# Finer weighing steps, router rows and gates copied by ScalarE, and router work spread over the dilated turn, in a four-layer attention kernel

### What is the reference?

```python
# softmax attention (L2): S = 784 tokens an image, 8 heads of 16
scores = jnp.einsum('bhqd,bhkd->bhqk', Qh, Kh) / jnp.sqrt(Dh)
attn = jax.nn.softmax(scores, axis=-1)
ctx = jnp.einsum('bhqk,bhkd->bhqd', attn, Vh)
# router with one pick (L2)
logits = xt @ Ws + bs
prob_max, routes = jnp.max(softmax(logits), -1), jnp.argmax(softmax(logits), -1)
# dilated attention (L3): 16 heads of 8, segments of 256, 512 (rate 2) and the rest (rate 4)
s = jnp.einsum('bhqd,bhkd->bhqk', qd, kd) * SCALE
od = jnp.einsum('bhqk,bhkd->bhqd', jax.nn.softmax(s, axis=-1), vd)
# layer norm ahead of each router
return (x - m) / jnp.sqrt(v + eps)
```

### What does the change do?

- Softmax turn: the steps after which bundles are weighed go from (10, 10, 18, 18, 26, 26, 29) to (9, 12, 15, 19, 23, 27, 29), one at a time, and the context is taken one step earlier.
- Both turns: the router rows come in two steps of 4 and 3 chunks, each into one rotating buffer, and ScalarE copies them out where VectorE did. The semaphore that tells that a rotating buffer is read becomes one for each buffer.
- Dilated turn: a weighing group becomes two steps of half the matmuls; ScalarE copies the gates; the root is no longer ScalarE's `Sqrt` but the shift and three Newton steps on VectorE that the softmax turn already had, run beside the picks; picks, ranks, places, gate and scatters are dealt over two turns, at most a few a head.

```diff
@@ -800,10 +798,11 @@
         self.SCT = 16 * NCH * K
         self.SCATTERS = NCH * K
         self.WEIGHTS = 16 * (6 if K == 1 else 5)
-        self.ROOT = 2 + 2 + 3 * NEWTON if K == 1 else 9
-        self.PICKS = self.ROOT + 8 if K == 1 else 16
+        self.RSQRT = 2 + 3 * NEWTON
+        self.ROOT = 2 + self.RSQRT if K == 1 else 2 + self.RSQRT
+        self.PICKS = self.ROOT + 8 if K == 1 else self.ROOT + 2
         self.PLACES = 5 if K == 1 else 11
-        self.PICK_LINKS = self.PICKS - 2 if K == 1 else 13
+        self.PICK_LINKS = self.PICKS - 2 if K == 1 else 12 + 2 + self.RSQRT - 1
...
@@ -821,16 +820,16 @@
         for dst, src in loads:
             act.dma_start(dst, src).then_inc(self.s_w, 16)
 
-    def pe_rows(self, pe, im, rot):
+    def pe_rows(self, pe, im, part, rot):
         nc, E = self.nc, self.ex.n
-        if im.lo == 0:
+        if im.lo == 0 and part == 0:
             pe.wait_ge(self.s_w, self.WEIGHTS)
             nc.tensor.matmul(rot[:, 0, 0:E], self.center[:], self.w[:], start=True, stop=True).then_inc(self.s_wp, 1)
             pe.wait_ge(self.s_wc, 1)
-        for c in range(NCH):
+        for n, c in enumerate(ROW_PARTS[part]):
             tok = self.R[:, im.e, c * TOK:(c + 1) * TOK]
-            nc.tensor.matmul(rot[0:TOK, c // 4, c % 4 * P:(c % 4 + 1) * P], tok, self.center[:], start=True, stop=True)
-            ins = nc.tensor.matmul(rot[0:TOK, 1, 3 * P + c * E:3 * P + (c + 1) * E], tok, self.wc[:], start=True, stop=True)
+            nc.tensor.matmul(rot[0:TOK, 0, n * P:(n + 1) * P], tok, self.center[:], start=True, stop=True)
+            ins = nc.tensor.matmul(rot[0:TOK, 1, n * E:(n + 1) * E], tok, self.wc[:], start=True, stop=True)
...
@@ -844,13 +843,15 @@
             dve.wait_ge(self.s_wp, 1)
             self.nc.vector.tensor_copy(self.wc[:], rot[:, 0, 0:self.ex.n]).then_inc(self.s_wc, 1)
 
-    def dve_rows(self, dve, im, rot):
-        nc, E = self.nc, self.ex.n
-        im.wait(dve, self.s_xt, lambda e: e)
-        im.wait(dve, self.s_cs, lambda e: self.PLACE_LINKS * e)
-        nc.vector.tensor_copy(self.xc[:, 0:4, :], rot[0:TOK, 0, :].rearrange("k (c d) -> k c d", c=4))
-        nc.vector.tensor_copy(self.xc[:, 4:NCH, :], rot[0:TOK, 1, 0:3 * P].rearrange("k (c d) -> k c d", c=3)).then_inc(self.s_xc, 1)
-        return nc.vector.tensor_copy(self.raw[:], rot[0:TOK, 1, 3 * P:3 * P + NCH * E].rearrange("k (c e) -> k c e", e=E))
+    def act_rows(self, act, im, part, rot):
+        nc, E, cs = self.nc, self.ex.n, ROW_PARTS[part]
+        if part == 0:
+            im.wait(act, self.s_xt, lambda e: e)
+            im.wait(act, self.s_cs, lambda e: self.PLACE_LINKS * (e - 1) + 4 if e else 0)
+        ins = nc.scalar.activation(self.xc[:, cs[0]:cs[-1] + 1, :], rot[0:TOK, 0, 0:len(cs) * P].rearrange("k (c d) -> k c d", d=P), ACT.Copy)
+        if part == 1:
+            ins.then_inc(self.s_xc, 1)
+        return nc.scalar.activation(self.raw[:, cs[0]:cs[-1] + 1, :], rot[0:TOK, 1, 0:len(cs) * E].rearrange("k (c e) -> k c e", e=E), ACT.Copy)
 
     def pool_square(self, pool, im):
         pool.wait_ge(self.s_xc, im.e + 1)
...
@@ -907,52 +912,53 @@
         yield
 
     def dve_picks_two(self, dve, im):
+        ch = Links(dve, self.s_ch, self.PICK_LINKS * im.e, self.PICK_LINKS)
+        two, norm = self.dve_best_two(ch), self.dve_norm(dve, im, ch)
+        for n in range(self.ROOT + 1):
+            if n > 0:
+                ch.ready()
+            if n < 12:
+                next(two)
+            if n > 0:
+                next(norm)
+            yield
+        ch.ready()
+        dve.wait_ge(self.s_rs, im.e + 1)
+        self.nc.vector.tensor_tensor(self.df[:, :, 0], self.gap[:], self.rstd[:], ALU.mult).then_inc(self.s_df, 1)
+        ch.done()
+        yield
+
+    def dve_best_two(self, ch):
+
+        nc, oh = self.nc, self.oh
+        for k in range(2):
+            src = self.raw if k == 0 else self.slot
+            ch.link(nc.vector.tensor_reduce(self.top[:, k, :], src[:], AX.X, ALU.max))
+            yield
+            ch.link(nc.vector.tensor_tensor(self.eq[:], src[:], self.over(self.top[:, k, :]), ALU.is_equal))
+            yield
+            ch.link(nc.vector.tensor_tensor(self.sc[:], self.eq[:], self.each(self.rev), ALU.mult))
+            yield
+            ch.link(nc.vector.tensor_reduce(self.best[:], self.sc[:], AX.X, ALU.max))
+            yield
+            ch.link(nc.vector.tensor_tensor(oh[:, k], self.sc[:], self.over(self.best[:]), ALU.is_equal))
+            yield
+            if k == 0:
+                ch.link(nc.vector.scalar_tensor_tensor(self.slot[:], oh[:, 0], -3e38, self.raw[:], ALU.mult, ALU.add))
+                yield
+        nc.vector.tensor_tensor(self.ohb[:], oh[:, 0], oh[:, 1], ALU.add).then_inc(self.s_oh, 1)
+        ch.link(nc.vector.tensor_tensor(self.gap[:], self.top[:, 1, :], self.top[:, 0, :], ALU.subtract))
+        yield
+
+    def dve_norm(self, dve, im, ch):
+
         nc = self.nc
-        ch = Links(dve, self.s_ch, self.PICK_LINKS * im.e, self.PICK_LINKS)
-        oh = self.oh
         dve.wait_ge(self.s_sq, im.e + 1)
         ch.link(nc.vector.tensor_reduce(self.total[:], self.xt[im.side][:], AX.X, ALU.add))
         yield
-        ch.ready()
-        nc.vector.tensor_scalar(self.var[:], self.total[:], 1.0 / P, 1e-5, ALU.mult, ALU.add).then_inc(self.s_var, 1)
+        ch.link(nc.vector.tensor_scalar(self.var[:], self.total[:], 1.0 / P, 1e-5, ALU.mult, ALU.add))
         yield
-        for k in range(2):
-            src = self.raw if k == 0 else self.slot
-            ch.ready()
-            ch.link(nc.vector.tensor_reduce(self.top[:, k, :], src[:], AX.X, ALU.max))
-            yield
...
-                nc.vector.reciprocal(self.rstd[:], self.std[:]).then_inc(self.s_rs, 1)
-                yield
-        ch.ready()
-        nc.vector.tensor_tensor(self.ohb[:], oh[:, 0], oh[:, 1], ALU.add).then_inc(self.s_oh, 1)
-        ch.link(nc.vector.tensor_tensor(self.gap[:], self.top[:, 1, :], self.top[:, 0, :], ALU.subtract))
-        yield
-        ch.ready()
-        dve.wait_ge(self.s_rs, im.e + 1)
-        nc.vector.tensor_tensor(self.df[:, :, 0], self.gap[:], self.rstd[:], ALU.mult).then_inc(self.s_df, 1)
-        ch.done()
-        yield
-
-    def act_root(self, act, im):
-        act.wait_ge(self.s_var, im.e + 1)
-        self.nc.scalar.activation(self.std[:], self.var[:], ACT.Sqrt).then_inc(self.s_std, 1)
+        yield from self.dve_rsqrt(ch)
 
     def dve_places(self, dve, im):
         ch = Links(dve, self.s_cs, self.PLACE_LINKS * im.e, self.PLACE_LINKS)
...
@@ -1060,17 +1061,15 @@
             ins = self.nc.tensor.transpose(rot[0:self.ex.n, c // 4, c % 4 * TOK:(c % 4 + 1) * TOK], self.gate[:, c, :], self.ident[0:TOK, 0:TOK])
         return ins
 
-    def dve_gate(self, dve, im, rot):
-
-        im.wait(dve, self.s_gd, lambda e: 16 * e)
+    def act_gate(self, act, im, rot):
+
+        im.wait(act, self.s_gd, lambda e: 16 * e)
         for b, cs in ((0, 4), (1, 3)):
-            ins = self.nc.vector.tensor_copy(self.turned[:, 4 * TOK * b:4 * TOK * b + cs * TOK], rot[0:self.ex.n, b, 0:cs * TOK])
+            ins = self.nc.scalar.activation(self.turned[:, 4 * TOK * b:4 * TOK * b + cs * TOK], rot[0:self.ex.n, b, 0:cs * TOK], ACT.Copy)
         return ins
 
-    def sp_gate(self, sp, im, s_free, pos):
-        dst = self.gates_t[:, im.e, :]
-        sp.wait_ge(s_free, pos + 1)
-        sp.dma_start(dst, self.turned[:]).then_inc(self.s_gd, 16)
+    def sp_gate(self, sp, im):
+        sp.dma_start(self.gates_t[:, im.e, :], self.turned[:]).then_inc(self.s_gd, 16)
...
@@ -1249,7 +1248,7 @@
     def weigh_after(n):
 
         ph, c = divmod(n, BPH)
-        return PH * ph + (10, 10, 18, 18, 26, 26, 29)[c]
+        return PH * ph + (9, 12, 15, 19, 23, 27, 29)[c]
 
     def steps(finish, exps, maxima, older):
 
@@ -1263,7 +1262,7 @@
                 if (exps and at == n) or (finish and at - UI == n):
                     out.append(("weigh", x))
             for ph in range(4):
-                at = PH * (ph + 1) + 6
+                at = PH * (ph + 1) + 5
                 if (exps and at == n) or (finish and at - UI == n):
                     out.append(("take", ph))
 
@@ -1277,8 +1276,8 @@
             if exps and k == 6:
                 out.append(("turn", 1))
             if finish:
-                out += {5: [("compact",)], 9: [("den",)], 13: [("add",)], 16: [("rows",)], 30: [("ranks",), ("soft",)]}.get(k, [])
-                out += [("pick", n) for n in range(21) if 18 + n // 2 == k] + [("place", n) for n in range(5) if 31 + n == k]
+                out += {5: [("compact",)], 9: [("den",)], 13: [("add",)], 16: [("rows", 0)], 18: [("rows", 1)], 34: [("ranks",), ("soft",)]}.get(k, [])
+                out += [("pick", n) for n in range(21) if 22 + n // 2 == k] + [("place", n) for n in range(5) if 35 + n == k]
             if older:
                 out += [("scatter", n, 2) for n in range(NCH) if 3 + 6 * n == k]
```

(134 more changed lines are left out.)

120 lines of the change are left out of this document (52 added, 68 removed).

### What does the profiler show before the change?

How to read it: one execution, slowest core, us unless ns; L and a number is a source line. 1 busy time by engine, 2 the same in 40 slices (tenths; PEclk the granted TensorE clock), 3 DMA queues, 4 the chain that set the end, 5 groups by cost and what they waited for, 6 DMA issues and landing times. The chain is left out here.

```text
span 3190.6 us, 63614 instructions
## 1 busy us (share of the span) xinstructions
PE 2720.5 (85%) x21060; PEld 1483.0 (46%) x21061; DVE 2120.3 (66%) x3976; ACT 1553.2 (49%) x3278; POOL 996.4 (31%) x1323
## 2 busy tenths in 40 slices
PE   8988799999999999999399889688888888728887
PEld 4545143333333434333299768354555554413334
DVE  6745777877777777774222268767777777646665
ACT  2246366666666666666155434444544444404442
POOL 0024011222222222222333474235655655630000
PEclk9989599999999999999699989788898898859998
DMA  2036522322223222220222234433232232032223
GB/s 87 1 122 228 80 38 41 57 47 43 43 48 53 52 43 43 44 43 9 90 62 62 69 121 159 100 54 60 59 65 60 59 65 60 24 121 61 60 59 118
DMA packets 209456, 215.90 MB, mean 68 GB/s; under 512 B 33280, under 2 KB 185152, under 8 KB 209216
## 3 DMA queue, kind: packets, MB, share of 16 engines
q1 hardware_dynamic: 180880, 175.22, 23.8%
q0 software_dynamic: 14336, 25.72, 3.0%
q10 hardware_dynamic: 14000, 11.73, 1.3%
HBM read 129.23 MB, written 81.90 MB: 66 GB/s over the span
## 5 line engine op out<-in xcount | busy, mean ns | idle before, releaser
L1544 ACT ACTIVATE attn_exps<-attn_sbank 128x392 f32<-128x392 f32 x1600 | 704.8, 504 | 466.3 <-PE attn_sbank L1461 461.5
L1589 DVE TENSOR_REDUCE attn_mx<-attn_rot 128x1 f32<-128x784 f32 x768 | 722.1, 967 | 187.4 <-PE attn_rot L1474 184.3
L2315 ACT ACTIVATE dil_exps<-dil_sbank 128x512 f32<-128x512 f32 x512 | 289.4, 598 | 364.4 <-PE dil_sbank L2213 361.2
L1474 PE MATMUL attn_rot<-attn_k,attn_q 96*128 96x392 bf16 x1536 | 402.0, 345 | 71.1 <-DVE attn_mx L1589 40.5
L1461 PE MATMUL attn_sbank<-attn_q,attn_k 99*128 99x392 bf16 x1536 | 450.5, 333 | 11.0 <-ACT attn_exps L1544 9.7
L2371 DVE TENSOR_REDUCE dil_mx<-dil_rot 128x4 f32<-128x1024 f32 x256 | 307.5, 1218 | 72.9 <-PE dil_rot L2223 70.7
L1501 PE MATMUL attn_acc<-attn_exps,attn_v 128*32 128x392 f32 x3584 | 349.8, 501 | 0.0
L1461 PEld LDWEIGHTS attn_sbank<-attn_q,attn_k 99*128 99x128 bf16 x1536 | 148.9, 98 | 269.3 <-ACT attn_exps L1544 134.7
L2704 PE MATMUL silu_ph<-silu_route_w,silu_xT 128*128 x424 | 238.2, 646 | 37.6 <-DVE silu_xT L2754 19.2
L1474 PEld LDWEIGHTS attn_rot<-attn_k,attn_q 96*128 96x128 bf16 x1536 | 117.8, 99 | 277.6 <-DVE attn_mx L1589 180.4
L2223 PE MATMUL dil_rot<-dil_k,dil_q 96*128 96x256 bf16 x1024 | 176.5, 302 | 75.5 <-DVE dil_mx L2371 49.5
(11 more groups left out here) (389 smaller groups left out, 4517.8 us busy)
## 6 DMA issues: line engine op xcount, KB each, us to landing
attn_q<-q_pieces SPq DMA_DIRECT2D x192, 98.0 KB, 3.5
attn_k<-k_pieces SPq DMA_DIRECT2D x192, 98.0 KB, 4.7
silu_x<-silu_rows SPq DMA_DIRECT2D x212, 64.0 KB, 1.7
dil_q<-dil_q_pieces SPq DMA_DIRECT2D x192, 66.0 KB
dil_k<-dil_k_pieces SPq DMA_DIRECT2D x192, 66.0 KB
q_pieces<-qkv_piece SPq DMA_DIRECT2D x16, 588.0 KB, 3.1
k_pieces<-qkv_piece SPq DMA_DIRECT2D x16, 588.0 KB, 4.2
v_rows<-qkv_v SPq DMA_DIRECT2D x16, 476.0 KB, 3.8
```

Of the source, the lines that this page charges most:

```text
L1474: ins = nc.tensor.matmul(rot[b][:, hf, 0:HS], q[nxt.side][g][0:QROWS, j, c * P:(c + 1) * P], k_[nxt.side][g][0:QROWS, j, cols], start=True ...
L1544: nc.scalar.activation(e_[:, n % NP, :], sbank[(n + t.side) % 3][:, 0:HS], ACT.Exp, scale=A_DIM ** -0.5).then_inc(s_ex, 1)
L1589: nc.vector.tensor_reduce(into, rot[b][:, :, 0:HS], AX.XY, ALU.max).then_inc(s_free, 1)
L2315: nc.scalar.activation(e_[:, k % NP, :], sbank[k % 3][:], ACT.Exp, scale=D_DIM ** -0.5).then_inc(s_ex, 1)
```

### How fast was the old version?

| what | value |
|---|---|
| median of 3 runs | 3198.56 us (3196.73 to 3207.51) |
| profiled execution | 3192.41 us |
| its span | 3190.6 us |
| mean granted TensorE clock | 0.92 of full |
| busy: PE, PEld, DVE | 2720.5, 1483.0, 2120.3 us |
| busy: ACT, POOL | 1553.2, 996.4 us |

### What happened to the run time?

The edit saved 2.6% of the run time.

The changed kernel takes 3113.54 us (median of 4 runs, 3103.39 to 3119.68) against 3197.64 us for the kernel before (4 runs): a ratio of 0.9743, with a 95% interval of 0.9713 to 0.9772. It is faster by 84.1 us. The two profiled executions differ by less, 72.7 us (spans of 3190.6 and 3117.9 us), and what follows is read from them.

The account below looks back on a forecast made before the run. TensorE was taken to bound the softmax turns; in the dilated turns neither engine is full, with VectorE the bound in router-heavy heads. Gains of 20 + 40 - 4 = 56 us gave 3142 us, range 3085 to 3185 us.

Parts of the forecast that it names:

- Direction and mechanism: Dilated turns: neither TensorE nor VectorE is full, router-heavy heads make TensorE wait, dealing them over two turns helps; chance faster 0.86.
- Most of the waits: Dilated turns: dealing router steps removes most of TensorE's waits, 49.5 us before maxima and 25.5 us before gates.
- One row: Dilated heads with many router steps: VectorE, busy 2.93 of 3 us at clock 0.50, is the bound and TensorE waits.
- The dilated term: Dilated turns: 40 us gained, 2.7 us for each of some 15 turns, part of the low-clock time included.
- The softmax term: Softmax turns: single bundles and rows copied by ScalarE even out the work of VectorE and TensorE, 20 us gained.
- The end of the stage: Last dilated turn: picks that nothing covers give 4 us back.
- Table loads off the path: Dilated turns: ScalarE loses two table loads of 1.28 us a turn, which were off the path.
- The other side: Both stages: late-freed rotating buffers and bunched scatters hold TensorE up 2 us a turn, clock falls more; 3225 us, chance 0.08.

### Why was the prediction right, and where its terms were off?

The main cause of the 84 us is the dilated turn: 14 full turns shrank from 673.6 to 597.4 us, and the stage up to the routed layer (from the first reciprocal of denominators, which comes once an image, to the turning of the tile table) from 752.9 to 678.1 us, while the softmax turns kept their length to 0.1 us. In the dilated turn, work that stood in lumps was spread: router steps of VectorE over two turns, weighing groups of TensorE in halves, and the end steps of the image (denominators, add, rows) away from each other. With the router steps and the weighing groups back in lumps, the kernel takes 3176.6 us, 60.8 of the 74.8 us are gone, and TensorE waits 113.2 us for VectorE's maxima instead of 27.7 us.

The time came out inside the range that was forecast, 28 us below the 3142 us forecast, in part because two errors ran against each other: the softmax turns gave nothing where 20 us were forecast, and the dilated turns gave 36 us more than forecast.

- **Direction and mechanism held.** The prediction said that neither TensorE nor VectorE is full in the dilated turn, that lumps make each wait for the other, and that dealing the router steps takes most of the waits away. The runs show the first two, and that the lumps of the two engines add up to more than their sum: halves gain 40.6 us when the router steps are bunched (738.9 to 698.3 us up to the routed layer) but 11.7 us when they are spread (689.8 to 678.1 us). A lump on one engine hurts most where the other engine has one as well. That this is because only two rotating buffers lie between them is the reading that fits; no kernel with more buffers was run.
- **"Most of the waits" was too much for dealing alone.** The waits that the forecast listed, for maxima (49.5 us) and ahead of the gates (25.5 us), fell to 27.7 us and nothing. A wait of 31.8 us for GpSimd is new, and 11.5 us for ScalarE's emptying of the accumulator took the place of 11.9 us for its exponentials. All idle time of TensorE in the stage fell by 36.1 us, from 161.8 to 125.6 us. Dealing alone is worth 20 us, with weighing in halves already there.
- **One row was read one-sidedly.** The forecast took a window of 3 us with VectorE busy 2.93 us and the clock at 0.50 as one in which VectorE is the bound. In the same window TensorE is busy 3.00 us. It runs slowly there and doesn't wait, so that row doesn't show the wait that it was taken for.
- **The dilated term was sized at half.** 40 us were forecast and 76.2 us measured in the 14 full turns. Of the 74.8 us up to the routed layer about half is idle time of TensorE (36.1 us), and the other 38.7 us came from matmuls that ran more often at the higher of the clock's two levels (2.4 GHz and not 1.2): the granted clock of the turns rose from 0.88 to 0.92. As an estimate from the rows, at most (1 - 0.88) x 710.8 = 85 us were lost to the low level before and (1 - 0.92) x 624.0 = 50 us after, 35 us less. The forecast had the low-clock time in its term only in part. It also left out three waits of the kernel before at the steps that end an image, 30.5 us in all:

```profile
PE dil_rot L2281 <- DVE main_resid L2398: 12.1, 14, 0.9
PE dil_rot L2297 <- DVE dil_mx L2371: 10.0, 14, 0.7
PE dil_rot L2265 <- DVE dil_mx L2371: 8.4, 14, 0.6
```

  They are under 1 us each in the kernel after. With these steps alone at their old places the kernel took 3146.2 us, 32.7 us more than the changed one (21.6 us in the profiled stage), and nothing in the forecast stood for them.
- **The softmax term was wrong in its sum.** 20 us were forecast, 0 measured. Single bundles did what was said, 13.8 us with the router rows in two steps and 17.8 us with the rows as before. The forecast's other half, that rows copied by ScalarE would also even things out, had the wrong sign: with one-step rows copied by VectorE and the picks four tiles earlier, as before the change, the kernel took 3096.0 us, and its softmax turns 17.7 us less than in the changed kernel. What moving copies of over a microsecond a turn off VectorE may have given, the rest of the row change cost and more. That gain and loss cancel to 0.1 us is chance.
- **What in the row change costs** is seen in the trace and wasn't tried by itself. With the picks four tiles later, the last of the normalizing runs just ahead of the turning of maxima. From the timeline of the changed kernel (start, us):

```profile
708.00 1.69 POOL L865 TENSOR_TENSOR gelu_route_xt<-attn_r_xc,attn_r_rstd 112x896 f32<-112x896 f32 x1 [1.87 <-DVE attn_r_rstd L987]
708.01 1.75 DVE L888 TENSOR_TENSOR attn_r_eq<-attn_r_raw,attn_r_rstd 112x56 f32<-112x56 f32 x1
...
710.70 0.51 PE L1476 MATMUL attn_rot<-attn_k,attn_q 96*128 96x392 bf16 x2 [0.61 <-DVE attn_mx L1594]
...
711.95 0.50 PE L1491 MATMUL attn_rot<-attn_ident,attn_mp 128*12 128x128 bf16 x6 [0.57 <-DVE attn_mx L1594]
...
713.21 0.51 PE L1476 MATMUL attn_rot<-attn_k,attn_q 96*128 96x392 bf16 x2 [0.48 <-DVE attn_mx L1594]
```

  A product of 56 elements a row holds VectorE 1.75 us, TensorE then waits three times within 3 us, and the clock is at its lower level from 714 to 717 us. It falls in the same way at 932, 1151 and 1441 us, each time 5 to 6 us after such a product began. The kernel before shows no stretch below 1.00 between 500 and 800 us. Which of the three parts of the row change (two steps, the engine, the later picks) makes most of the 17.7 us stays open.
- **The end of the stage held.** 4 us were forecast for picks that nothing covers in the last turn. From the last full turn to the routed layer the changed kernel takes 80.7 us, and with the router steps dealt as before 76.7 us: 4.0 us. The stretch behind the last reciprocal alone grew by 12.0 us, but most of that is router work that stood ahead of this mark before.
- **Table loads off the path: held.** With two loads of 1.28 us added back to every dilated turn the kernel took 3114.9 us against 3113.5 us. The copies of rows and gates in the dilated turn, which the forecast netted against the new Newton steps, are also worth nothing that can be measured: back on VectorE they gave a dilated span of 621.9 us against 624.0 us.
- **The other side's mechanism exists.** Scatters bunched in the second half of the turn do stand in front of GpSimd's splitting of the maxima: TensorE waits 31.8 us for it in 13 turns, close to the 2 us a turn that the forecast gave its unfavourable case. With the router steps dealt as before that wait was 1.4 us. The part of that case with rotating buffers freed late by ScalarE did not show in the dilated turns: TensorE waits 0.7 us for ScalarE's copy of the gates. The stage was 74.8 us shorter all the same. The time of that case, 3225 us, doesn't follow from its own price: 2 us a turn in some 31 turns is 62 us, which on top of the forecast of 3142 us gives 3204 us, and what the clock was to add wasn't worked out.

What stays open: 14 us between 738.9 us, with router steps and weighing groups back in lumps, and the 752.9 us of before. The places of the end steps are worth 21.6 us when all else is spread, so they may own it, but they weren't put back together with the other two.

### What carries over to other kernels?

When two engines hand work over through two buffers and neither is full, cut the lumps of both engines and lay them apart, and judge the parts together: here two cuts were worth 38 us one by one and 63 us together, by the measured times. Read the clock of such a stage beside the waits, since a wait that goes away may also bring back the higher level. And when work moves to an idler engine, look at what its new place in the order collides with: two parts of one change cancelled here to 0.1 us, and only putting one back showed it. A span between two marks is safe only as long as no work changes sides of a mark: here 12 us seemed to be lost behind one, and 4 us were.

### What did the runs show of the hardware?

- A small VectorE product of two tensors in SBUF is held for as long as a long GpSimd product runs. The product of 112x56 took 1750 ns on average over 14 turns of the changed kernel and 326 ns before, where another small operation (975 ns) fell beside GpSimd's instead. In the instance above it ended at 709.76 us, 0.07 us after GpSimd's, and in all 16 turns it ended within 0.1 us after it. The Trainium skill, "SBUF — State Buffer", section "Who interferes with whom", says that a VectorE instruction with two SBUF inputs contends with a GpSimd instruction that reads SBUF, and that the pair of ports they share is an exclusive lock; the trace agrees. In the dilated turns the Newton steps paid for it as well: products of 112x7 took 594 ns on average there, against 171 ns in the softmax turns of the same kernel.
- The clock fell to its lower level after gaps of TensorE that were short one by one. The longest wait ahead of the fall at 714 us was 0.61 us, and TensorE had been busy 2.39 us from 708 to 711 us and 1.95 us from 711 to 714 us.
- Going between full-width matmuls and those that fill 32 columns has a price: 0.80 us for one bundle and 1.46 us for two in a row. The Trainium skill, "TensorEngine Tiling (Array Packing)", section "Key Properties", says that a change of the tiling mode drains the engine; the 0.14 us that each split of a pair adds between starts agrees with that, though no run here separates it from other causes.
